# Graph layer on one core: sort groups of 112, 136 and 144 columns, unchecked offsets, and another dealing of the work over the edge turns

## Chip, cores and metric

One core of a Trainium2 chip runs the whole program. The metric is the device time of one execution in microseconds; lower is better. It is 1431.47 us before the change (median of 3 runs, 1430.27 to 1431.93).

## What is computed

A layer over 3125 nodes (25 tiles of 128 rows, 256 columns) and 50000 edges, all in fp32:

```
xn = layernorm(x)
g  = relu(segment_sum((xn @ w_gnn)[dst] * edge_weight[:, None], src, 3125))
a  = linear attention of layernorm(xn), 8 heads of 32, rank 4
m  = gelu(layernorm(a + xn) @ W1 + b1) @ W2 + b2 + (a + xn)        (256 -> 1024 -> 256)
y  = x + g + m
out = y + two of eight experts (silu-gated, hidden 682) of layernorm(y)
```

## The kernel before, in words

The edges come sorted by another index, so the kernel first sorts them by the tile of 128 rows that they are added to. An edge table of 464 tiles (58 turns of 8) is built in three **groups** of edge columns, `WIDTHS = (128, 128, 136)` (L30). A group is ranked (`edge_rank`, seven steps divided by `yield`: a one-hot, a scan along the columns, carries through TensorE, the tile that owns each table column, 25 placements, a tree of adds, integer splitting), then permuted by `sort_unit`, once for each four columns (L608, L610, L613 on VectorE build one-hots; 16 matmuls at L1292 gather the fields), and read out by `unpack`. Groups 0, 1 and 2 have 32, 32 and 34 such units and 152, 152 and 160 table columns (`ROOMS`).

**Before the turns.** TensorE folds weights (L1304 to L1318). ScalarE copies the bias products (L1054), takes the square root for the layernorm (L1042), and writes the normalised tiles (L1060). A loop over 13 pairs of node tiles on TensorE transposes them (L1332) and multiplies (L1342); its second product waits for `owners_known`, which VectorE sends at L588. From the fifth pair on each pass also takes one `sort_unit` of group 0. The rest of group 0 follows the loop. The support rows go to `support_scratch` by one DMA (L355). GpSimd clears the accumulator (L441) and from then on gathers 128 support rows per indirect DMA (L457), 464 in all, eight a turn, into a ring of three turns.

**The turns.** A turn has four slots; slot s handles edge tiles 2s and 2s+1. VectorE makes one-hots for the next turn (L716), loads the eight offsets of the turn from `edge_owner` to registers and checks each against its bounds (L855), and adds each product to its tile of `acc` (L865). ScalarE scales the one-hots (L1172); TensorE multiplies them with the gathered rows (L1499), at most two slots ahead of the adds. In the same slots a written schedule deals other work to every engine: the steps of `edge_rank` for groups 1 and 2 (`RANK_AT`), their sort units (`unit_slots`), and the **beats** of `mix` (attention, then the MLP in chunks of four tiles: L1453 up, L1464 down, L1438 transposes). `BEATS` holds pairs (slot, beats due by then), joined by straight lines; `mix` has 149 beats, of which the MLP is those from 36 on.

SyncE loads the expert weights behind the work that frees their space (L361), six loads from turn 38 on. GpSimd may gather a turn only when its group's table is ready.

**After the turns.** The router and its sort (L1524 to L1563, VectorE's L906 to L981), then 56 expert tiles (L1583, L1605), in which the change touches nothing.

Of the kernel before, what the change touches and what calls it, by code (L numbers as in the profile page):

```python
# [5 lines left out]
P = 128  # L6
NODES, C, EDGES = 3125, 256, 50000
KC = C // P
TT = -(-NODES // P)
# [8 lines left out]
FT = FF // P  # L18
# [10 lines left out]

WIDTHS = (128, 128, 136)  # L30
GROUPS = len(WIDTHS)
# [12 lines left out]
CH = 4  # L44
# [5 lines left out]
RANK_STEPS = 7  # L50
RANK_AT = [None, [2 * n for n in range(RANK_STEPS)], [28 + 4 * n for n in range(RANK_STEPS)]]
BEATS = ((0, 0), (54, 35), (138, 87), (212, 149))

def unit_slots():

    slots, first = {}, RANK_AT[1][-1] + 2
    for n in range(UNITS[1]):
        slots[first + n * 52 // UNITS[1]] = UNIT0[1] + n
    second = max(slots) + 3  # L60
    for n in range(UNITS[2]):
        slots[second + 2 * n] = UNIT0[2] + n
    return slots
# [13 lines left out]

def has_beat(s):
    return beats_before(s + 1) > beats_before(s)

def gps_layer(nc, x, src, dst, edge_w, w_gnn, wx_t, w_qkv, ln1_g, ln1_b, bx, w_o, b_o, ln2_g, ln2_b,
# [13 lines left out]
    with ctx:  # L96
# [53 lines left out]
        WIDE0 = spot[0]  # L150
        wide_area = area(FT * CH * P + KC * CH * P)
        hidT = wide_area[:, 0:FT * CH * P].rearrange("p (f n) -> p f n", f=FT)
        z2T = wide_area[:, FT * CH * P:].rearrange("p (k n) -> p k n", k=KC)
        W_MAX = max(WIDTHS)
# [238 lines left out]
        def _(pool):  # L393
# [40 lines left out]

            pool.wait_ge(fold_in, 16 * 6)
            for v in range(2):
                for k in range(KC):
                    pool.tensor_copy(vbc[:, v, k, :], vecs[:, 1 + v, k:k + 1].to_broadcast([P, P])) \
                        .then_inc(vectors_spread, 1)  # L440
            pool.memset(acc[:, 0:sup0], 0.0).then_inc(acc_zeroed, 1)  # L441
            pool.wait_ge(weights_in, 16 * 9)
# [75 lines left out]
        def _(dve):  # L518
# [35 lines left out]
            def edge_rank(g):  # L554
# [17 lines left out]
                nc.vector.tensor_reduce(owner_col[:, :], owner_oh[:, :, :], X, ALU.add).then_inc(owner_columns, 1)  # L572
                yield
                for k in range(K):
                    nc.vector.scalar_tensor_tensor(cumv[:, k, :], cumv[:, k, :], d[:, k:k + 1], ohv[:, k, :],
                                                   ALU.add, ALU.mult).then_inc(rank_placed, 1)
                    if k == K // 2:
                        yield
# [3 lines left out]
                while left > 1:  # L582
# [3 lines left out]
                    left -= n  # L586
                dve.wait_ge(owner_rows, g + 1)
                nc.vector.tensor_scalar(edge_owner[:, TILES0[g]:TILES0[g] + ROOMS[g]],  # L588
                                        B[RANK_BANK][0:1, 2 * P:2 * P + ROOMS[g]], float(K - 1), float(C),
                                        ALU.min, ALU.mult).then_inc(owners_known, 1)  # L590
                yield
# [253 lines left out]
            for i in range(TURNS):  # L845
# [5 lines left out]
                if i + 1 < TURNS:  # L851
# [4 lines left out]
                    edge_owner[0:1, i * HALF:(i + 1) * HALF], engines=[mybir.EngineType.DVE],  # L856
                    min_val=0, max_val=(TT - 1) * C)
                for m in range(4):
                    s = 4 * i + m
                    dve.wait_ge(edge_products, 2 * s + 2)  # L860
                    for k in range(2):
                        if 2 * s + k:
                            dve.wait_ge(acc_added, 2 * s + k)
                        part = acc[:, ds(offsets[2 * m + k], C)]
                        nc.vector.tensor_tensor(part, B[EDGE_BANKS[m % 2]][:, k * C:(k + 1) * C], part, ALU.add) \  # L865
                            .then_inc(acc_added, 1)
                    for g in (1, 2):
                        if s in RANK_AT[g]:
                            advance(ranking[g])
                    if s in UNIT_AT or s in UNPACK_AT:  # L870
                        advance(sorting)
                    if has_beat(s):
                        advance(mixing)
# [162 lines left out]
        def _(act):  # L1036
# [9 lines left out]
            for m in range(KC):  # L1046
                act.wait_ge(fold_products, m + 1)
                nc.scalar.activation(wraw[:, m, :], B[m][:, 0:QKV], ACT.Copy).then_inc(raw_copied, 1)
                for part, cols in ((wgx[:, m, C:QKV], slice(C, QKV)), (wfoldv[:, m, :], slice(0, C))):
                    nc.scalar.activation(part, B[m][:, cols], ACT.Identity, scale=vecs[:, 0, m:m + 1]) \  # L1050
                        .then_inc(folded, 1)
            act.wait_ge(bias_product, 1)
            for part, at in ((bqk[:, :], B[2][:, 0:QK]), (bv[:, :], B[3][:, 0:KC])):
                nc.scalar.activation(part, at, ACT.Copy).then_inc(biases_copied, 1)  # L1054
            square_root()

# [122 lines left out]
            for i in range(TURNS):  # L1179
                for m in range(4):  # L1180
                    if i + 1 < TURNS:
# [4 lines left out]
                        scale_tiles(i + 1, m)  # L1186
                    if has_beat(4 * i + m):
                        advance(mixing)
# [71 lines left out]
        def _(pe):  # L1260
# [88 lines left out]
            for r in range(PAIRS + 1):  # L1349
                if r < PAIRS:  # L1350
                    transpose_tokens(r)
                if r:
# [3 lines left out]
                    if r >= 5:  # L1356
                        sort_unit(done, 0)
                        done += 1
            for u in range(done, UNITS[0]):
# [129 lines left out]
            for i in range(TURNS):  # L1489
                for m in range(4):  # L1490
# [16 lines left out]
                    if s - 1 in UNIT_AT:  # L1507
                        advance(sorting)
                    if has_beat(s):
                        advance(mixing)  # L1510
# [177 lines left out]
```

## Time and profile before

| | |
|---|---|
| median of 3 runs | 1431.47 us |
| the profiled execution | 1431.95 us |
| its span, first to last instruction | 1430.1 us |
| TensorE, matmul | 1147.6 us busy (80%) |
| VectorE | 741.3 us (52%) |
| GpSimd | 686.4 us (48%) |
| ScalarE | 366.4 us (26%) |
| mean granted TensorE clock | 0.913 of 2.4 GHz |

### The profile page before, as it was taken

The numbers are of one execution on the slowest core, as the hardware profiler recorded it, in microseconds if no ns is written. First come the engines' busy times: TensorE is split into PE (matmuls) and PEld (weight loads), VectorE is DVE, ScalarE is ACT, GpSimd is POOL, SyncE is SP. The second block draws the span as 40 slices with busy tenths as digits, with TensorE's granted clock in tenths as the row PEclk, the third lists the DMA queues.
The fourth block names the chain that finished last, engine by engine and source line by source line (L and its number), as shares of the span: only waits on it lengthen the run. The fifth ranks groups of instructions, "written<-read, shape, count | busy, mean of one in ns | idle before, by whom it ended". The sixth has DMA issues, their size and how long they took to land.

```text
span 1430.1 us, 19985 instructions
## 1 busy us (share of the span) xinstructions
PE 1147.6 (80%) x5833; PEld 868.8 (61%) x5834; DVE 741.3 (52%) x1583; ACT 366.4 (26%) x954; POOL 686.4 (48%) x721
## 2 busy tenths in 40 slices
PE   3786548655587898788999876469999999999994
PEld 2565337544455666566766654257777777777773
DVE  8678785678866767675445345652222222222221
ACT  2521021111223242233343232602121221212120
POOL 5000876454455777676777772033333333433331
PEclk8899678877799999999999897779999999999997
DMA  6020232211223332235444656421212121211213
GB/s 210 1 93 8 78 91 85 61 47 59 59 62 76 96 89 86 85 91 86 135 133 135 244 181 119 194 88 30 33 30 36 29 36 30 33 33 30 36 26 104
DMA packets 52124, 113.70 MB, mean 80 GB/s; under 512 B 10918, under 2 KB 33702, under 8 KB 51366
## 3 DMA queue, kind: packets, MB, share of 16 engines
q0 software_dynamic: 33024, 75.53, 22.6%
q1 hardware_dynamic: 19032, 37.34, 7.5%
q8 instruction: 32, 0.52, 0.2%
q14 instruction: 36, 0.29, 0.1%
HBM read 95.54 MB, written 20.50 MB: 81 GB/s over the span
## 4 chain that ended last, share of the span: by engine, by line
PE 64%; DVE 22%; issue 5%; DMA 3%; DVEq 2%; POOL 2%; SPq 1%; ACT 0%; POOLq 0%; ACTq 0%
PE bank L1583 18%; PE bank L1605 10%; PE bank L1499 10%; PE bank L1292 6%; DVE W2R L865 5%; PE bank L1453 5%; PE bank L1464 5%; DVE R L613 5%; PE bank L1592 3%; DMA W2R<-support_scratch,shared 2%; PE bank L1342 2%; POOL W2R L457 2%; DVE R L608 2%; DVE R L610 2%; DVEq L855 2%
## 5 line engine op out<-in xcount | busy, mean ns | idle before, releaser
L457 POOL DMA_INDIRECT W2R<-support_scratch,shared x464 | 492.0, 1060 | 352.9 <-issue 125.8
L865 DVE TENSOR_TENSOR W2R<-bank,W2R 128x256 f32 x464 | 196.4, 423 | 267.7 <-PE bank L1499 181.3
L1499 PE MATMUL bank<-W2R,shared 128*128 128x256 f32 x928 | 265.4, 423 | 52.3 <-DMA W2R<-support_scratch,shared 22.9
L1583 PE MATMUL bank<-R,WM 128*128 x896 | 277.5, 452 | 0.3 <-issue 0.3
L1499 PEld LDWEIGHTS bank<-W2R,shared 128*128 128x128 f32 x928 | 189.4, 212 | 114.2 <-issue 42.3
L1172 ACT ACTIVATE shared<-shared 128x128 f32<-128x128 bf16 x464 | 146.5, 389 | 436.8 <-DVE shared L716 436.8
L1292 PE MATMUL bank<-R 128*128 128x152 bf16 (+1 forms) x1568 | 139.6, 243 | 106.7 <-DVE R L613 106.1
L1583 PEld LDWEIGHTS bank<-R,WM 128*128 128x128 f32 x896 | 166.1, 190 | 70.7 <-issue 1.9
L1292 PEld LDWEIGHTS bank<-R 128*128 128x128 bf16 x1568 | 116.6, 103 | 143.8 <-DVE R L613 128.9
L996 DVE TENSOR_TENSOR WM<-WM,bank 128x342 f32<-128x342 f32 x112 | 57.2, 511 | 248.9 <-ACT WM L1236 248.9
L1605 PE MATMUL bank<-W2R,WM 114*128 x672 | 154.4, 379 | 0.8 <-DVE WM L1005 0.8
L1605 PEld LDWEIGHTS bank<-W2R,WM 114*128 114x128 f32 x672 | 127.4, 190 | 26.5 <-issue 1.0
L1236 ACT ACTIVATE WM<-bank 128x342 f32<-128x342 f32 x112 | 51.0, 456 | 355.3 <-PE bank L1583 355.3
L613 DVE TENSOR_TENSOR R<-R 128x1024 bf16<-128x1024 bf16 x196 | 126.0, 684 | 0.0
L501 POOL DMA_INDIRECT sum_scratch<-WM,dst_ring x56 | 89.6, 1601 | 49.8 <-POOL dst_ring L498 45.3
L498 POOL COPY dst_ring<-shared 128x1 int32 (+1 forms) x56 | 10.2, 183 | 193.5 <-DVE WM L1012 191.1
L1464 PE MATMUL bank<-WM,R 128*128 128x256 f32 x400 | 98.6, 391 | 4.4 <-DVE M L828 4.4
L1453 PE MATMUL bank<-R,WM 128*128 128x512 f32 (+1 forms) x224 | 95.9, 553 | 0.1
L1464 PEld LDWEIGHTS bank<-WM,R 128*128 128x128 f32 x400 | 77.0, 196 | 17.1 <-DVE M L828 5.6
L1012 DVE TENSOR_SCALAR WM<-bank,shared 128x256 f32<-128x256 f32 x56 | 27.1, 484 | 100.4 <-PE bank L1605 100.4
L477 POOL DMA_INDIRECT WM<-normalised_scratch,src_ring x56 | 56.8, 1014 | 45.2 <-POOL src_ring L474 43.7
L1155 ACT ACTIVATE R<-bank,b 128x512 f32<-128x512 f32 (+1 forms) x56 | 35.9, 642 | 108.7 <-PE bank L1453 108.4
(253 smaller groups left out, 991.2 us busy)
## 6 DMA issues: line engine op xcount, KB each, us to landing
W2R<-support_scratch,shared POOLq DMA_INDIRECT x464, 2.8
W2R<-in_w_down SPq DMA_DIRECT2D x1, 5472.0 KB
R<-in_x SPq DMA_DIRECT2D x5, 640.0 KB, 8.8
support_scratch<-W2R SPq DMA_DIRECT2D x1, 3200.0 KB, 10.9
R<-in_w SPq DMA_DIRECT2D x2, 1600.0 KB, 10.9
sum_scratch<-M SPq DMA_DIRECT2D x5, 640.0 KB, 4.5
normalised_scratch<-M SPq DMA_DIRECT2D x1, 3200.0 KB, 15.6
out_rows_dram<-sum_scratch SPq DMA_DIRECT2D x1, 3125.0 KB, 12.0
```

The costliest lines, as they stand in the source:

```text
L457: pool.indirect_dma_start(gathered[:, n, :], None, support_d, bass.IndirectOffsetOnAxis(ap=tab_dst[:, col:col + 1].bitcast(u32), axis=0),) ...
L501: pool.indirect_dma_start(sum_d, bass.IndirectOffsetOnAxis(ap=dst_ring[:, s:s + 1].bitcast(u32), axis=0), y_ring[:, s, :], None, compute_o ...
L613: nc.vector.tensor_tensor(oh_f[:, i, :, :, :], oh_q[:, i, :, :].unsqueeze(1).to_broadcast([P, 4, P, 2]), fields[:, a + i, :, :].unsqueeze( ...
L865: nc.vector.tensor_tensor(part, B[EDGE_BANKS[m % 2]][:, k * C:(k + 1) * C], part, ALU.add) \
L996: nc.vector.tensor_tensor(h_ring[:, a, :], g_ring[:, a, :], B[2 * a + 1][:, 0:HH], ALU.mult) \
L1172: nc.scalar.activation(S[:, n, :], hits[:, i % 2, m, :, k], ACT.Copy, scale=tab_w[:, col:col + 1]) \
L1292: ins = mm(B[FIELD_BANKS[f // 2]][:, n:n + ROOMS[g]], oh_f[:, a, f, :, s], oh_j[:, a, :, s], start=opens and f % 2 == 0, stop=last and a = ...
L1453: ins = mm(B[UP_BANKS[f % 2]][:, 0:n * P], w1[:, k, f * P:(f + 1) * P], z2T[:, k, 0:n * P], start=(k == 0), stop=(k == KC - 1))
L1464: ins = mm(down[:, i * C:(i + 1) * C], hidT[:, f, (2 * h + i) * P:(2 * h + i + 1) * P], w2[:, f, :], start=(f == 0), stop=(f == FT - 1))
L1499: mm(B[EDGE_BANKS[m % 2]][:, k * C:(k + 1) * C], S[:, i % 2 * HALF + 2 * m + k, :], gathered[:, i % RING * HALF + 2 * m + k, :], start=Tru ...
L1583: ins = mm(B[part][:, 0:HH], exT_ring[:, s, k, :], R1[:, ds(e * (KC * W13) + (k * W13 + part * HH), HH)], start=(k == 0), stop=(k == KC - 1))
L1605: ins = mm(B[7][:, 0:C], hT_ring[:, f, :], w2_e[:, ds(e * (NHB * C) + f * C, C)], start=(f == 0), stop=(f == NHB - 1))
```

## The change

The widths become 112, 136 and 144, so the groups have 28, 34 and 36 units (98 in all, as before) and 136, 160 and 168 table columns (464 as before). In the loop over pairs TensorE takes three sort units a pass in place of one. The offsets are loaded without the check. The row of owners is read out of PSUM before the 25 placements, not after the tree. GpSimd clears the accumulator before it waits for the weights to fold; ScalarE takes the first square root before it waits for the bias product. The schedule of the turns is dealt anew: no beat before slot 20, 40 by slot 128, and 109 in the 100 slots up to 228.

```diff
-WIDTHS = (128, 128, 136)
+WIDTHS = (112, 136, 144)
...
-RANK_AT = [None, [2 * n for n in range(RANK_STEPS)], [28 + 4 * n for n in range(RANK_STEPS)]]
-BEATS = ((0, 0), (54, 35), (138, 87), (212, 149))
+FIRST_SLOT = [t // 2 for t in TILES0]
+RANK_AT = [None, [3 * n for n in range(RANK_STEPS)], [FIRST_SLOT[1] - 6 + 2 * n for n in range(RANK_STEPS)]]
+BEATS = ((0, 0), (20, 0), (128, 40), (228, 149))
...
-    slots, first = {}, RANK_AT[1][-1] + 2
-    for n in range(UNITS[1]):
-        slots[first + n * 52 // UNITS[1]] = UNIT0[1] + n
-    second = max(slots) + 3
-    for n in range(UNITS[2]):
-        slots[second + 2 * n] = UNIT0[2] + n
+    slots = {}
+    for g in range(1, GROUPS):
+        first, last = RANK_AT[g][-1] + 2, FIRST_SLOT[g] - 6
+        for n in range(UNITS[g]):
+            slots[first + n * (last - first) // UNITS[g]] = UNIT0[g] + n
     return slots
...
-def has_beat(s):
-    return beats_before(s + 1) > beats_before(s)
+def beats_at(s):
+    return range(beats_before(s), beats_before(s + 1))
...
+            pool.memset(acc[:, 0:sup0], 0.0).then_inc(acc_zeroed, 1)
             pool.wait_ge(fold_in, 16 * 6)
...
-            pool.memset(acc[:, 0:sup0], 0.0).then_inc(acc_zeroed, 1)
...
+                dve.wait_ge(owner_rows, g + 1)
+                nc.vector.tensor_scalar(edge_owner[:, TILES0[g]:TILES0[g] + ROOMS[g]],
+                                        B[RANK_BANK][0:1, 2 * P:2 * P + ROOMS[g]], float(K - 1), float(C),
+                                        ALU.min, ALU.mult).then_inc(owners_known, 1)
                 for k in range(K):
                     nc.vector.scalar_tensor_tensor(cumv[:, k, :], cumv[:, k, :], d[:, k:k + 1], ohv[:, k, :],
...
-                    min_val=0, max_val=(TT - 1) * C)
+                    min_val=0, max_val=(TT - 1) * C,
+                    skip_runtime_bounds_check_because="every owner is clamped to the last tile where it is computed")
...
-                    if has_beat(s):
+                    for _ in beats_at(s):
                         advance(mixing)
...
+            square_root()
             act.wait_ge(bias_product, 1)
             for part, at in ((bqk[:, :], B[2][:, 0:QK]), (bv[:, :], B[3][:, 0:KC])):
                 nc.scalar.activation(part, at, ACT.Copy).then_inc(biases_copied, 1)
-            square_root()
...
                     if r >= 5:
-                        sort_unit(done, 0)
-                        done += 1
+                        for u in range(done, min(done + 3, UNITS[0])):
+                            sort_unit(u, 0)
+                        done = min(done + 3, UNITS[0])
```

Counted from the two schedules: before, the units of group 1 stand at slots 14 to 64 and those of group 2 at 67 to 133; now at 20 to 60 and at 76 to 140. The ranking of group 2 moves from slots 28 to 52 to slots 62 to 74. Slots 64 to 128 hold 39 beats before and 24 now; the last MLP rows are added at slot 212 before and 228 now.

TensorE in the loop over pairs, before (L1332 transposes, L1342 token products, L1292 sort units):

```order
L1332 MATMUL bank<-ident,M 128x128 x4
L1342 MATMUL bank<-shared,R 128x320 x4
L1292 MATMUL bank<-R 128x152 x16
L1332 MATMUL bank<-ident,M 128x128 x4
L1342 MATMUL bank<-shared,R 128x320 x4
L1292 MATMUL bank<-R 128x152 x16
```

and now:

```order
L1333 MATMUL bank<-ident,M 128x128 x4
L1343 MATMUL bank<-shared,R 128x320 x4
L1293 MATMUL bank<-R 128x136 x48
L1333 MATMUL bank<-ident,M 128x128 x4
L1343 MATMUL bank<-shared,R 128x320 x4
L1293 MATMUL bank<-R 128x136 x48
```

Each pass takes 48 sort matmuls where it took 16, on 136 columns where there were 152; behind the loop 64 are left where there were 384.

VectorE at the start of the second turn, before (L737 and L738 are a beat of `mix`):

```order
L865 TENSOR_TENSOR W2R<-bank,W2R 128x256
L737 TENSOR_REDUCE probs<-R 128x200
L738 TENSOR_TENSOR R<-R,probs 128x25x32
L716 TENSOR_TENSOR shared<-iota,shared 128x1024
L855 TENSOR_LOAD shared
L855 ISA x16
L865 ISA
L865 TENSOR_TENSOR W2R<-bank,W2R 128x256
```

and now:

```order
L538 COPY rank_s<-R 128x25
L716 TENSOR_TENSOR shared<-iota,shared 128x1024
L855 TENSOR_LOAD shared
L866 ISA
L866 TENSOR_TENSOR W2R<-bank,W2R 128x256
```

The 16 register instructions of the check are gone from each of the 58 turns, and the beat has moved to a later slot.

## Rows read from the trace of the kernel before

**Rows 1.** Busy time by stretch: us from:to, length, PE PEld DVE ACT POOL, clock, DMA share, GB/s

```profile
147.95:233.70 85.75, 50.49 (x222) 38.46 (x221) 62.69 (x127) 17.58 (x46) 67.63 (x56) 0.68 0.29 86
233.70:429.80 196.10, 125.64 (x751) 99.67 (x751) 144.23 (x319) 36.24 (x101) 101.78 (x89) 0.82 0.21 59
429.80:626.60 196.80, 162.69 (x991) 120.73 (x991) 137.44 (x289) 58.41 (x161) 133.67 (x130) 1.00 0.31 87
626.60:883.50 256.90, 219.47 (x885) 163.59 (x883) 123.95 (x271) 90.14 (x253) 181.96 (x185) 0.93 0.51 139
883.50:956.00 72.50, 40.29 (x238) 28.12 (x239) 50.70 (x107) 28.31 (x57) 9.40 (x7) 0.77 0.47 172
...
654.60:791.80 137.20, 131.60 (x506) 95.08 (x507) 67.18 (x144) 59.71 (x161) 101.90 (x105) 0.99 0.47 125
```

**Rows 2.** The same stretches, VectorE's adds of L865 alone

```profile
147.95:233.70 85.75, 16.92 (x40) 0.68 0.29 86
233.70:429.80 196.10, 37.16 (x88) 0.82 0.21 59
429.80:626.60 196.80, 54.15 (x128) 1.00 0.31 87
626.60:883.50 256.90, 88.21 (x208) 0.93 0.51 139
```

**Rows 3.** Chain of waits, 25 to 50 us and 131 to 149 us: start, us, what

```profile
29.70 0.23 ACT ln L1042
```

```profile
133.68 1.34 PE bank L1292 x16
...
138.98 1.20 POOL W2R L457
```

**Rows 4.** Timeline, 18 to 64 us

```profile
22.41 2.27 DVE L643 TENSOR_SCALAR ln<-ln 128x25 f32<-128x25 f32 x1
...
47.94 4.49 PE L1342 MATMUL bank<-shared,R 128*128 128x320 f32 x8 [8.78 <-DVE shared L588]
...
52.69 2.32 PE L1342 MATMUL bank<-shared,R 128*128 128x320 f32 x8
```

**Rows 5.** Timeline of VectorE, 91 to 95.5 us

```profile
91.13 0.41 DVE L608 TENSOR_TENSOR R<-iota,R 128x512 bf16<-128x512 bf16 x1
...
93.18 0.42 DVE L608 TENSOR_TENSOR R<-iota,R 128x512 bf16<-128x512 bf16 x1
```

**Rows 6.** DMA issues: KB each, us from issue to landing

```profile
support_scratch<-W2R SPq DMA_DIRECT2D x1, 3200.0 KB, 10.9
```

**Rows 7.** Timeline of GpSimd and of VectorE, 155 to 164 us

```profile
155.95 0.95 POOL L457 DMA_INDIRECT W2R<-support_scratch,shared  x1 [0.30 <-issue]
157.21 6.53 POOL L457 DMA_INDIRECT W2R<-support_scratch,shared  x1 [0.30 <-issue]
```

```profile
156.17 6.81 DVE L532 TENSOR_TENSOR_SCAN R<-R 128x3200 f32<-128x3200 bf16 x1
```

**Rows 8.** The instructions of L855: duration ns min/median/max, first and last start

```profile
L855 DVEq FUSED_REGOPS  x464: 183/183/216, 140.0 to 872.2; - x155
L855 DVEq SEQ_ASSERT  x464: 23/23/41, 140.3 to 872.5; - x155
```

**Rows 9.** Timeline of TensorE, 705 to 722 us

```profile
717.90 1.03 PE L1499 MATMUL bank<-W2R,shared 128*128 128x256 f32 x4
718.77 1.88 PE L1453 MATMUL bank<-R,WM 128*128 128x512 f32 x4
720.48 1.03 PE L1499 MATMUL bank<-W2R,shared 128*128 128x256 f32 x4
```

**Rows 10.** Timeline of TensorE at a granted clock of 0.5, 373 to 378 us

```profile
374.62 2.21 PE L1292 MATMUL bank<-R 128*128 128x152 bf16 x16 [9.74 <-DVE R L613]
376.63 2.00 PE L1499 MATMUL bank<-W2R,shared 128*128 128x256 f32 x4
```

**Rows 11.** Chain of waits at the end of the turns

```profile
870.82 7.31 DMA W2R<-support_scratch,shared
```

More of the change, by code:

```diff
@@ L150, in gps_layer @@
         WIDE0 = spot[0]
-        wide_area = area(FT * CH * P + KC * CH * P)
+        wide_area = area(max(FT * CH * P + KC * CH * P, TT * max(WIDTHS) * 3 // 2))
         hidT = wide_area[:, 0:FT * CH * P].rearrange("p (f n) -> p f n", f=FT)
-        z2T = wide_area[:, FT * CH * P:].rearrange("p (k n) -> p k n", k=KC)
+        z2T = wide_area[:, FT * CH * P:FT * CH * P + KC * CH * P].rearrange("p (k n) -> p k n", k=KC)
         W_MAX = max(WIDTHS)
@@ L586, in edge_rank @@
                     left -= n
[L587 to L590, printed above, removed]
                 yield
@@ L1186, in _ @@
                         scale_tiles(i + 1, m)
-                    if has_beat(4 * i + m):
+                    for _ in beats_at(4 * i + m):
                         advance(mixing)
@@ L1508, in _ @@
                         advance(sorting)
-                    if has_beat(s):
+                    for _ in beats_at(s):
                         advance(mixing)
```

## The prediction, made before the changed kernel ran

> **What bounds the kernel now.** I read the stretches first [rows 1]. Their borders are VectorE's adds, two to a slot [rows 2]: 40, 88, 128 and 208 of them, so the turns split into slots 0 to 20, 20 to 64, 64 to 128 and 128 to 232. Every stretch has another limit.
>
> Up to the first add at 147.95 us the chain runs through VectorE [rows 3]: the square root at 29.70 us, placements and tree, the read of the owners that ends just ahead of 47.94 us [rows 4], then sort units until the last matmuls of group 0 at 133.68 us, and the first gather at 138.98 us. TensorE's second token product starts only behind the owners, 8.78 us idle [rows 4]; from there each pass takes one sort unit, although VectorE can make one in 2.05 us [rows 5].
>
> In slots 0 to 128 VectorE is busy 144 of 196 us and 137 of 197 us, and a further share of it is the offset check, which is not counted as busy: eight pairs of 183 + 23 ns with gaps, 0.275 us each, 2.2 us a turn [rows 8]. TensorE is at 64% and 83%. In slots 128 to 212 TensorE sets the pace: an edge slot starts 0.86 us after the one before it and a beat of the MLP takes 1.72 us [rows 9]. Behind slot 212 there are no beats left, and the gathers bound: one each 0.95 + 0.30 us [rows 7], 10.1 us a turn, and the last of them lands late [rows 11]. So GpSimd, which had slack everywhere before, is the floor of the tail. The stretch behind the turns is 546.5 us and keeps its work.
>
> **Terms of the sum.** It is made against the profiled execution, 1431.95 us (span 1430.1), which is 0.5 us above the median of the runs.
>
> *Up to the first add.* The clearing of the accumulator moves ahead, so L643, an operation on 25 columns, no longer takes 2.27 us beside it [rows 4], and the square root no longer waits for the bias product: the root comes some 4 us earlier. VectorE then adds one 0.3 us read of the owners, placements and tree on 112 columns instead of 128 (about 1 us less of some 11), and starts sort units at about 44 us instead of 49. The owners are known at about 33 us instead of 47.9, so the token products start about 12 us earlier: the fifth is done at about 49 us. From there nine passes, each 2.6 us of token work (2.32 us of products [rows 4] and the part of the transposes that shows) and three units. On TensorE that is 2.6 + 3 x 1.1 = 5.9 us (a unit's matmuls last 1.34 us in rows 3 when each waits for its one-hots, less in a row), on VectorE 3 x 2.0 = 6.0 us [rows 5]: I take 6.2 for the passing back and forth. 27 units are done at 103 us, the 28th at 104; nine readouts of 0.33 us bring the table to about 106 us. The last token product is in about 97 us, its copy at 98, and the store needs 10.9 us [rows 6]: 109. So the store, not the table, is late now. First gather at 109.9 instead of 138.98: **-29 us**. The b1 products (4.5 us) stand behind the last unit and end at about 108, under the store. Ends: -22, if the passes take 7 us; -33, if the store is overlapped better.
>
> *Slots 0 to 20.* 20 adds pairs, 5 one-hots and the ranking of group 1 come to some 53 us on VectorE, with no beats; gathers are needed up to number 44: 44 x 1.26 = 55, plus some 11 us of gathers that stand still beside ranking operations, the largest 6.53 us beside the scan [rows 7], less the 4 before slot 0. I take 62 instead of 85.75: **-24 us**.
>
> *Slots 20 to 64.* VectorE busy: adds 37.2 [rows 2], 11 one-hots 7.5, 34 units at 2.05 = 70, readout 3, beats 0 to 16 some 13, the first step of group 2's ranking 2: 132 us. Busy to elapsed was 196/144 = 1.36, and 1.24 once the check's uncovered 1.5 us a turn (2.2 less the 0.68 us one-hot that runs beside it) is out. The floor of the ratio is 1.12, the gaps around each add. With fewer heavy beats on TensorE in the way I take 1.2: 158 instead of 196.1, **-38 us** (ends 148 and 165).
>
> *Slots 64 to 128.* Adds 54.2, one-hots 11, 29 units 59.5, most of group 2's ranking 23.5, and beats 16 to 40, among them the 13 residual pairs, 26: 174 x 1.2 = 209 instead of 196.8, **+12 us** (ends 195 and 217).
>
> *Slots 128 to 232.* Nearly the whole MLP lies here now. TensorE: 44 up beats at 1.72 [rows 9], 50 down beats, eight matmuls of 256 columns for four of 512, that I take as equal, the small last chunk and the transposes 9: 170 us; 100 slots at 0.86: 86; seven sort units at 1.2: 8. Together 265 us. In the comparable stretch before, 654.6 to 791.8 us [rows 1], the schedule has 24 + 20 such beats, 60 slots and two transposes: 129 of 137.2 us, a ratio of 1.064. So 282 us, plus 5 us for the last four slots without beats and 1 to the border: 288 instead of 256.9, **+31 us** (ends 272, without any loss, and 305, at 1.13). What goes is the gathering floor of the tail: 26 turns at 10.1 us are 263 us, below 288, and GpSimd may run three turns ahead, so the late landing of rows 11 has cover.
>
> *Work at no cost.* The two added columns in the rooms of groups 1 and 2 (160 and 168) cost L610 and the matmuls a few hundredths of a microsecond a unit, inside the ratio. The weight loads move later: those behind the last residual from slot 198 to 217, the last from 212 to 228, close to the end of the turns. Their cover is the router, 72.5 us at a DMA share of 0.47 [rows 1]; were that gone, each microsecond of delay of the stored rows would be added. I take 0, ends 0 and +8.
>
> **Sum:** -29 - 24 - 38 + 12 + 31 = -48, so 1384 us. All ends together never fall on one side; half of them give 1362 and 1412.
>
> **A rule weighed.** The row shows a gather of 6.53 us that begins one microsecond into a scan of 6.81 us and ends with it [rows 7]. But in slots 64 to 128, with 32 sort units, 130 gathers were busy 133.67 us [rows 1], 1.03 each against 0.95 alone: about 0.3 us for a unit, not 2.05. The Trainium skill, page "SBUF — State Buffer", section "SBUF: two separate sides", says that a VectorE operation in a two-port mode holds a port pair that GpSimd shares for its whole length, so that descriptors of indirect DMAs cannot be written. Were it so for all of a sort unit, the denser units would bound the gathers; that is the second rival.
>
> **Rivals.**
> 1. *The passes starve* (9%). TensorE and VectorE take turns instead of overlapping, because only two units fit in the ring: 2.6 + 3 x 2.05 = 8.75 us a pass, 79 us for nine, the last product at about 119, the store at 130: prologue -8. For it: VectorE stops at the third unit while TensorE multiplies. Against: the ring holds 4 us of VectorE's work and the token work is 2.6. Time 1405.
> 2. *Sort units stop the gathers* (7%). 88 x 1.26 + 34 x 2.05 = 181 us in slots 20 to 64 and 161 + 59 + 7 = 227 in 64 to 128, 41 us over my terms: 1425. Against it stands the 1.03 us above.
> 3. *The clock falls in slots 20 to 128* (7%), the other side. The beats have gone and TensorE is less busy there, 55 to 65% of the time. Granted was 0.82 at 64% busy and 1.00 at 83% [rows 1]. At half clock a unit takes 2.21 and a slot 2.00 us [rows 10] instead of 1.34 and 1.03 [rows 3, 9]. Slots 20 to 64: 44 x 2.0 + 34 x 2.21 + 20 for the attention products = 183; slots 64 to 128: 128 + 64 + 35 = 227; at the same 1.2, since TensorE then leads: 220 and 272, or 125 us more: 1509. It makes the kernel slower once more than two fifths of this comes. The Trainium skill, page "TensorE: Matmul & The Clock Gate", section "What's actually happening", has the clock at one of two levels by how busy TensorE was of late, which would halve it there; the rows had the upper level most of the time at a similar load.
> 4. *The dealing only moves time* (12%): slots 0 to 232 take their 735.5 us as before, since what the first half gains the second gives back, and only the prologue counts: 1403.
> 5. *The check is not removed*: the order of instructions shows it gone, so no chance.
>
> **Chances.** My forecast 65%; rivals 9, 7, 7 and 12%. The range 1362 to 1412 holds the forecast's own ends and rivals 1 and 4; outside lie rivals 2 and 3 and the combined ends. A difference of 0.2%, about 3 us, is what a measurement of this kernel can tell from none. Faster by more: 0.88. Within: 0.04, from rival 2 with a slower tail. Slower: 0.08, rival 3 and a little of late weight loads.
>
> **What would show it.** First gather near 110 us, with the landing of the support store ahead of it and not the last readout; nine passes of about 6.2 us with 48 sort matmuls each; no SEQ_ASSERT; slot 20 near 181, slot 64 near 339, slot 128 near 548, last add near 835 us; in the last hundred slots TensorE busy over 90% at clock 1.0, and gathers that wait for buffers, not the reverse. The prediction is wrong if slots 20 to 128 take over 385 us, or if the last stretch takes over 305.

## The result, and the profile after

The changed kernel takes 1381.86 us (median of 4 runs, 1379.60 to 1384.02) and the kernel before 1431.31 us in the same session: a ratio of 0.966, 95% interval 0.964 to 0.968. The forecast was 1384. The profiled execution took 1380.29 us, its span is 1378.5.

The stretches of the changed kernel, at the same borders as [rows 1] (first add, slots 20, 64 and 128, last add, end of the router). Columns: us from:to, length, busy time and instructions of PE, PEld, DVE, ACT, POOL, granted clock, DMA share, GB/s.

```profile
119.70:182.20 62.50, 33.62 (x90) 22.32 (x90) 43.80 (x97) 9.78 (x32) 50.45 (x40) 0.69 0.28 82
182.20:341.40 159.20, 111.36 (x845) 92.26 (x844) 129.13 (x267) 35.16 (x103) 102.64 (x95) 0.90 0.35 79
341.40:541.20 199.80, 134.60 (x800) 103.49 (x800) 165.20 (x364) 46.73 (x137) 153.93 (x138) 0.89 0.30 91
541.20:832.00 290.80, 276.17 (x1179) 204.56 (x1176) 138.79 (x296) 110.44 (x286) 184.10 (x187) 0.98 0.47 124
832.00:904.00 72.00, 40.47 (x237) 27.93 (x237) 50.31 (x107) 28.25 (x57) 9.39 (x7) 0.77 0.47 173
```

The adds alone (now L866) confirm the borders, with 40, 88, 128 and 208 of them as in [rows 2]:

```profile
119.70:182.20 62.50, 16.95 (x40) 0.69 0.28 82
182.20:341.40 159.20, 37.05 (x88) 0.90 0.35 79
341.40:541.20 199.80, 53.89 (x128) 0.89 0.30 91
541.20:832.00 290.80, 88.05 (x208) 0.98 0.47 124
```

Term by term, in microseconds:

| stretch | before | forecast | after | change |
|---|---|---|---|---|
| up to the first add | 147.95 | 119 | 119.7 | -28.2 |
| slots 0 to 20 | 85.75 | 62 | 62.5 | -23.3 |
| slots 20 to 64 | 196.1 | 158 | 159.2 | -36.9 |
| slots 64 to 128 | 196.8 | 209 | 199.8 | +3.0 |
| slots 128 to the last add | 256.9 | 288 | 290.8 | +33.9 |
| behind the turns | 546.6 | 546.5 | 546.5 | 0 |

The chain of waits at the start (start, us, what) shows the store of the support, not the table, as what the first gather waits for:

```profile
97.50 1.14 PE bank L1343 x4
...
98.98 0.28 ACT W2R L1077
...
99.28 11.26 DMA support_scratch<-W2R
...
110.82 1.19 POOL W2R L457
```

Its ends were forecast at 98, 109 and 109.9. TensorE's timeline shows two passes of the loop over pairs, 6.42 us apart (64.35 to 70.77), each with 48 sort matmuls on L1293; 6.2 was forecast:

```profile
64.35 1.26 PE L1293 MATMUL bank<-R 128*128 128x136 bf16 x16 [0.62 <-DVE R L613]
...
65.89 2.32 PE L1343 MATMUL bank<-shared,R 128*128 128x320 f32 x8
68.04 2.10 PE L1293 MATMUL bank<-R 128*128 128x136 bf16 x32
70.77 1.26 PE L1293 MATMUL bank<-R 128*128 128x136 bf16 x16 [0.62 <-DVE R L613]
```

The turn's own line L855 has nothing left but the load of the offsets:

```profile
L855 DVEq TENSOR_LOAD <-shared x58: 591/596/842, 111.0 to 819.0; - x58
```

The end of the turns is where the profile does not look as forecast. From 740 us on the chain of waits runs through GpSimd and the landings of gathers:

```profile
740.91 1.40 POOL W2R L457
...
788.59 0.96 POOL W2R L457
789.85 10.02 DMA W2R<-support_scratch,shared
799.91 1.15 PE bank L1501 x4
...
810.00 16.46 DMA W2R<-support_scratch,shared
826.51 3.80 PE bank L1501 x8
```

A landing that took 7.31 us before [rows 11] takes 16.46 us now, and TensorE waits for it. Why GpSimd's lead there is too short for it stands in the waits of 540 to 835 us (engine, line, what it waited for, us in total, times, longest):

```profile
POOL W2R L457 <- issue: 51.8, 170, 0.3
POOL W2R L457 <- DVE shared L635: 25.2, 1, 25.2
...
PE bank L1501 <- DMA W2R<-support_scratch,shared: 8.9, 4, 5.3
```

L635 ends the readout of the last group's table, at 593.8 us. GpSimd stood still for 25.2 us until it came; from there 168 gathers at the 1.26 us of [rows 7] take 212 us, and 593.8 + 212 = 806, close to the 810.00 of the last issue. TensorE is done with the tiles before the last four at about 821 us, 11 us behind that issue. So GpSimd still has a lead, of some 11 us, and a landing of 16.46 us is more than it covers: TensorE waits 5.3 us at the last one and 8.9 us for landings in all.

### The profile page after: what moved, and what is told of

The parts are those of the page before. It is cut to its first block, busy times and chain, and to the rows that moved or that the text cites. A ratio compares the mean times of both kernels' runs of the same rounds, so it can differ in the third digit from the quotient of the medians.

```text
span 1378.5 us, 19055 instructions
## 1 busy us (share of the span) xinstructions
PE 1134.5 (82%) x5833; PEld 861.7 (63%) x5834; DVE 738.8 (54%) x1583; ACT 366.2 (27%) x954; POOL 691.0 (50%) x721
## 4 chain that ended last, share of the span: by engine, by line
PE 61%; DVE 21%; POOL 7%; issue 5%; DMA 4%; DVEq 1%; POOLq 0%; ACT 0%
PE bank L1585 19%; PE bank L1607 10%; PE bank L1501 8%; POOL W2R L457 7%; PE bank L1293 6%; DVE W2R L866 5%; PE bank L1455 4%; DVE R L613 4%; PE bank L1466 4%; PE bank L1594 3%; DMA W2R<-support_scratch,shared 2%; DVE R L608 2%; DVE R L610 1%; PE bank L1343 1%; DVE R L579 1%
## 5 line engine op out<-in xcount | busy, mean ns | idle before, releaser
L457 POOL DMA_INDIRECT W2R<-support_scratch,shared x464 | 498.0, 1073 | 286.7 <-issue 130.4
L866 DVE TENSOR_TENSOR W2R<-bank,W2R 128x256 f32 x464 | 195.9, 422 | 235.2 <-PE bank L1501 201.2
L1501 PE MATMUL bank<-W2R,shared 128*128 128x256 f32 x928 | 268.5, 424 | 50.4 <-DMA W2R<-support_scratch,shared 38.7
L1293 PE MATMUL bank<-R 128*128 128x168 bf16 (+2 forms) x1568 | 136.2, 241 | 93.6 <-DVE R L613 93.1
L1293 PEld LDWEIGHTS bank<-R 128*128 128x128 bf16 x1568 | 114.8, 101 | 128.8 <-DVE R L613 117.3
L1466 PE MATMUL bank<-WM,R 128*128 128x256 f32 x400 | 94.8, 382 | 0.8 <-DVE M L828 0.7
```

Of the source, the lines that this page charges most:

```text
L457: pool.indirect_dma_start(gathered[:, n, :], None, support_d, bass.IndirectOffsetOnAxis(ap=tab_dst[:, col:col + 1].bitcast(u32), axis=0),) ...
L1293: ins = mm(B[FIELD_BANKS[f // 2]][:, n:n + ROOMS[g]], oh_f[:, a, f, :, s], oh_j[:, a, :, s], start=opens and f % 2 == 0, stop=last and a = ...
L1466: ins = mm(down[:, i * C:(i + 1) * C], hidT[:, f, (2 * h + i) * P:(2 * h + i + 1) * P], w2[:, f, :], start=(f == 0), stop=(f == FT - 1))
L1501: mm(B[EDGE_BANKS[m % 2]][:, k * C:(k + 1) * C], S[:, i % 2 * HALF + 2 * m + k, :], gathered[:, i % RING * HALF + 2 * m + k, :], start=Tru ...
```

## The experiments

All are timed against the kernel before on the same chip; there it took 1427.77 us (runs e1 to e4), 1430.41 (e5 to e8) and 1433.94 (e9 to e12), so ratios are compared, not times. A difference of ratios is given in microseconds of the 1431 that the kernel before takes. The last three columns are starts in the profiled execution; "table 2" is the last operation of the readout of group 2's table.

| run | edit | median us | ratio (95%) | first gather | table 2 | last add |
|---|---|---|---|---|---|---|
| before | none | 1431.31 | 1 | 139.0 | 651.6 | 882.5 |
| changed | the whole change | 1381.86 | .966 (.964 to .968) | 110.8 | 593.8 | 831.0 |
| e1 | checked again | 1432.95 | 1.003 (1.001 to 1.005) | 110.5 | 646.4 | 885.8 |
| e2 | one unit a pass | 1389.6 | .971 (.968 to .975) | 116.4 | 605.7 | 842.9 |
| e3 | table 2 earlier | 1374.68 | .961 (.959 to .964) | 110.6 | 575.0 | 824.4 |
| e4 | rows spread | 1368.84 | .958 (.954 to .961) | 108.5 | 595.6 | 821.3 |
| e5 | before, unchecked | 1398.52 | .979 (.975 to .983) | 138.4 | 621.5 | 848.2 |
| e6 | old widths | 1381.06 | .966 (.964 to .968) | 121.6 | 602.8 | 827.6 |
| e7 | beats earlier | 1394.95 | .974 (.971 to .977) | 110.9 | 618.7 | 845.2 |
| e8 | e3 and e4 | 1372.5 | .960 (.958 to .962) | 111.2 | 572.0 | 822.1 |
| e9 | e4, 50 beats by slot 128 | 1373.45 | .959 (.956 to .962) | 107.9 | 597.9 | 822.3 |
| e10 | e4, 30 beats by slot 128 | 1382.52 | .965 (.962 to .968) | 111.0 | 586.2 | 832.6 |
| e11 | square root late | 1387.92 | .968 (.965 to .972) | 115.1 | 602.3 | 840.4 |
| e12 | before, rows spread | 1431.87 | .999 (.996 to 1.001) | 141.4 | 661.0 | 884.8 |

**The check: e1 and e5.**

```diff
-                    min_val=0, max_val=(TT - 1) * C,
-                    skip_runtime_bounds_check_because="every owner is clamped to the last tile where it is computed")
+                    min_val=0, max_val=(TT - 1) * C)
```

e1 puts the check back into the changed kernel, e5 takes it alone out of the kernel before.

> The changed kernel with the check of the offsets put back, nothing else. Theory A, my prediction's: in slots 20 to 128 VectorE sets the pace and the check's uncovered 1.5 us a turn comes back for 27 turns, so slots 20 to 128 take some 40 us more, the table of the last group is ready some 40 us later and the whole is slower by 35 to 45 us, about 1420. Theory B: the check mostly lies in waits for TensorE, and only what the chain of the kernel before showed for it, 2% of the span, comes back: 15 to 28 us, 1397 to 1410. Theory C: no cost, within 3 us of 1382.

> The kernel before with the offsets loaded without the check, nothing else. The check put back into the changed kernel cost 54 us, as much as the whole change gives. Theory A (the check is worth the same everywhere): 2.0 us a turn in slots 0 to 128, 45 to 55 us faster, so that prologue and dealing together bring nothing. Theory B (the terms of my prediction): the tail of the kernel before is bound by gathers, and in slots 64 to 128 TensorE stands at 83%, so only the 15 to 35 us come that VectorE led, 1393 to 1413, and the rest is the prologue's. Theory C: under 10 us.

With the check back, the whole gain is gone (1.003): 0.037 of ratio, 53 us, more than any of e1's theories allowed. Its removal alone is worth 0.021, 30 us, within theory B of e5. So everything else in the change brings +0.003 with the check in place, the removal alone -0.021, and both -0.034: together they bring more than the sum of their parts. The stretches say where. Slots 64 to 128 of e1, and then of e5:

```profile
359.00:591.90 232.90, 148.94 (x804) 115.29 (x803) 166.13 (x365) 47.67 (x139) 156.14 (x140) 0.82 0.26 79
```

```profile
405.50:596.80 191.30, 161.54 (x988) 120.08 (x987) 136.08 (x290) 57.70 (x158) 134.90 (x128) 1.00 0.32 89
```

VectorE's counted work is 166 us in e1 and 165 in the changed kernel, yet the same slots take 232.9 and 199.8 us: 33.1 us over 16 turns, 2.07 us a turn, nearly all of the 2.2 us of [rows 8]. In e5 the same removal gives back 196.8 - 191.3 = 5.5 us, 0.34 a turn, where TensorE is busy 161.5 us at full clock, 84% of the stretch, and VectorE 136. The chain of waits agrees: in slots 64 to 128 the check's own instructions hold 8.5% of it in e1, 19.8 us, and 1.9% in the kernel before, 3.7 us. In the other three stretches the check is worth much the same in either dealing, 22 us in e1 and 28 in e5 (whose stretches take 77.0, 181.1 and 252.2 us), so nearly all of the interplay lies in these slots. I read this as VectorE not being alone in setting the pace there before, while the new dealing packs VectorE in slots 64 to 128, where each of its microseconds counts.

There is one rival. The granted clock is 0.82 in e1 where it is 0.89 in the changed kernel, and TensorE is busy 14.3 us longer with the same matmuls, so part of the 33.1 us could be the clock's. TensorE's two main lines hold about 57 us of the chain there in e1 and 60 in the changed kernel, which speaks against it; the two were not separated by a run.

**Three units a pass, the widths, the square root: e2, e6, e11.**

```diff
-                        for u in range(done, min(done + 3, UNITS[0])):
-                            sort_unit(u, 0)
-                        done = min(done + 3, UNITS[0])
+                        sort_unit(done, 0)
+                        done += 1
```

```diff
-WIDTHS = (112, 136, 144)
+WIDTHS = (128, 128, 136)
```

```diff
-            square_root()
             act.wait_ge(bias_product, 1)
...
                 nc.scalar.activation(part, at, ACT.Copy).then_inc(biases_copied, 1)
+            square_root()
```

> The changed kernel with one sort unit a pass instead of three in the loop over pairs. Theory A: the passes shrink to 3.7 us, the store lands near 94 us, but 19 units at 2.0 us follow the loop, so the readout ends at about 39 + 82 + 3 = 124 us and the first gather is at 125 instead of 110.8: slower by 13 to 15 us, 1396. Theory B: units two and three of a pass cost TensorE as much as they save and the first gather stays at 111 to 115: within 4 us of 1382.

> The changed kernel with groups of 128, 128 and 136 columns, everything else as changed. My sum: 4 more units at 2.0 us ahead of the turns and 16 columns more to rank, 1 us: the 27 units of the passes end as before, five are left instead of one, readout at about 117 us, first gather at 118 to 121 instead of 110.8. In the turns 4 units fewer, 8 us of VectorE's work times 1.2. Theory A: the two cancel within 6 us: 1376 to 1388 on the scale of the changed kernel. Theory B: the narrow first group is worth its full 8 us because the turns are bound by gathers behind the last table anyway: 1386 to 1392.

> The changed kernel with one small edit undone: ScalarE takes the square root after the copies of the biases, as in the kernel before, and so after the wait for bias_product. Theory A (the chain of before had ScalarE L1042 at 29.70, the wait for the square root held VectorE's first sort step): first gather 3 to 6 us later than 110.5, ratio .968 to .970. Theory B (the prologue's start is bound by transfers and the passes, the place of the root is nothing): first gather within 1 us of 110.5, ratio .966 plus or minus .002.

e2: the table is late again (115.2 us) and the first gather comes 5.6 us later; with what it loses behind that, the ratio is 0.0055 higher, 8 us, between its two theories. e6: the first gather comes 10.8 us later, but 29 sort units and not 34 stand in slots 20 to 64, which are 16.7 us shorter (142.5 against 159.2), and the ratio is the same, as theory A has it. The widths have moved time and gained none. e11: the copies end at 29.93 us and the root starts behind them, as in [rows 3]:

```profile
29.64 0.22 ACT bqk L1055
...
29.95 1.28 ACT L1043
31.23 0.01 issue
31.24 0.23 ACT ln L1043
```

The first gather is 4.3 us later (115.1 against 110.8). That is theory A. Later stretches of that execution are no shorter. The ratio is 0.0024 higher, 3.5 us, but its interval overlaps that of the changed kernel, so the gather is shown to be later and the time is not shown to be longer. So of the 28 us up to the first gather the root carries 4, the widths 11 and the grouping of the passes 6 more; the rest, some 7 us, is left to the earlier read of the owners and what else moved, by difference only: that part wasn't tried alone, and parts undone one by one need not add up where store and table take turns in being late.

**The end of the turns: e3, e7, e4, e8.** e3 finishes the units of group 2 eight slots earlier, e7 moves beats forward, to 87 by slot 138 as in the kernel before:

```diff
-        first, last = RANK_AT[g][-1] + 2, FIRST_SLOT[g] - 6
+        first, last = RANK_AT[g][-1] + 2, FIRST_SLOT[g] - (6 if g == 1 else 14)
```

```diff
-BEATS = ((0, 0), (20, 0), (128, 40), (228, 149))
+BEATS = ((0, 0), (20, 0), (76, 30), (138, 87), (212, 149))
```

e4 changes which rows the gathers of empty places fetch. The table of a group has more places than edges; in an empty one all fields are 0, so it fetches row 0 with weight 0. e4 gives an empty place the number of its own partition instead, by two operations more in each readout (e8 is e3 and e4 together):

```diff
+                link(nc.vector.tensor_scalar(a, B[FIELD_BANKS[0]][:, 256:256 + n], 0.0, tile_col[:, 0:1], ALU.is_equal,
+                                             ALU.mult))
+                link(nc.vector.tensor_tensor(tab_dst[:, at:at + n], tab_dst[:, at:at + n], a, ALU.bitwise_or))
```

> The changed kernel with the units of group 2 packed into slots 76 to 132 instead of 140, so that its table is read out 8 slots earlier. Theory G: the last stretch is bound by gathers, from the readout of that table on (596 us): 168 x 1.26 = 212 us, plus the late landing of the last ones, 16 us. Then the 25 us wait of GpSimd before that table goes or nearly goes, and the last add comes 8 to 20 us earlier, until TensorE's own 276 us of work in that stretch bound it: 1362 to 1374. Theory T: the last stretch is bound by TensorE alone and the time stays within 4 us of 1382, though the wait of GpSimd has gone.

> The changed kernel with beats dealt as 30 by slot 76, 87 by slot 138 and 149 by slot 212, so more of the MLP in slots 76 to 138. Theory G (the end is the last table's readout plus 168 gathers and their landing): whatever is added ahead of slot 142 delays that readout. 35 more beats of 1.72 us lie ahead of it, of which the idle time of TensorE in slots 64 to 128, 33% of 200 us, can hide a part: the readout comes 15 to 40 us later and the end with it, 1395 to 1420. Theory T (TensorE's sum decides, wherever the beats lie): within 6 us of 1382. Theory L (beats late are bad): faster by more than 6 us.

> The changed kernel with two more VectorE operations in each readout, which give every table place that holds no edge the row number of its partition instead of row 0. Packets of the last 8 to 12 gathers of each group, which fetch row 0 for all or nearly all partitions, took 730 to 850 ns in the trace of the changed kernel against 210 ns elsewhere. Theory R: it is the one row that makes them slow. Then all packets take 200 to 240 ns, the landing that ends the turns drops from 16.5 us to about 3 us, and the kernel is faster by 8 to 20 us: 1362 to 1374. Theory W: it is the weight loads that fill the queues, packets at the ends of the groups stay at 700 ns or more and the time stays within 3 us of 1382.

> Both edits that were faster by themselves: the empty table places spread over the rows (10 us faster) and the table of group 2 read out 8 slots earlier (4 to 5 us faster). Theory G: they act on the same floor, the last gather, and behind it TensorE's own sum of 276 us in the last stretch takes over: less than the 15 us of both together, 1364 to 1368 on this chip's scale. Theory S: independent, 1362 or below.

e3: the table comes 18.8 us earlier, the wait for L635 is gone from the list of waits, TensorE waits for no landing, and the last add comes 6.6 us earlier, a little less than theory G's 8. The intervals of the two ratios only just touch. The last stretch is now TensorE's, 267 of 274 us at full clock:

```profile
551.10:825.00 273.90, 267.25 (x1114) 197.83 (x1111) 130.35 (x279) 110.05 (x286) 181.36 (x186) 1.00 0.47 127
```

e7 is the test from the other side. It takes 46 us of TensorE's work out of the last stretch, and the end does not come earlier but 14.2 us later, with the table at 618.7 us:

```profile
348.20:570.80 222.60, 183.12 (x988) 133.97 (x988) 166.80 (x359) 65.05 (x170) 157.50 (x141) 0.91 0.28 83
570.80:846.00 275.20, 230.18 (x966) 168.44 (x963) 131.74 (x288) 93.11 (x257) 181.00 (x186) 0.93 0.49 130
```

TensorE is at 84% there, and waits 40.6 us for landings where the changed kernel waits 8.9:

```profile
PE bank L1501 <- DMA W2R<-support_scratch,shared: 40.6, 19, 7.5
```

618.7 + 212 us of gathers = 831, the last issue is at 832.0, and the last landing and adds bring 845. That is theory G.

e4 leaves the table where it was (595.6 for 593.8) and issues its last gather no earlier (811.0 for 810.0), and yet its last add comes 9.7 us earlier; its last stretch is 10.4 us shorter. So what it gains is the landings' time and not GpSimd's. The queue of the gathers in the 15 us up to the last landing of each (queue: packets, MB, share of 16 engines), first of the changed kernel from 811 us on, then of e4 from 800 us on:

```profile
DMA packets 415, 1.73 MB, mean 115 GB/s; under 512 B 135, under 2 KB 135, under 8 KB 382
q0 software_dynamic: 382, 1.01, 85.1%
```

```profile
DMA packets 791, 2.69 MB, mean 179 GB/s; under 512 B 259, under 2 KB 259, under 8 KB 736
q0 software_dynamic: 720, 1.95, 39.8%
```

382 packets take 0.851 x 16 x 15 = 204 us of engine time, 0.53 us each; 720 take 95.5 us, 0.13 each, with the same share of small ones. The instruction stream of the gathers is the same; only the addresses differ. The weight loads are still there, so theory W is out. TensorE then waits 1.0 us for landings in all, is busy 97% of the last stretch (here to 1 us behind the last add), and the clock stays full:

```profile
542.00:822.30 280.30, 272.66 (x1178) 202.06 (x1175) 139.47 (x298) 110.17 (x286) 183.18 (x187) 1.00 0.39 124
```

e8 is no better than e4 (theory G): both edits take away the same wait, and behind it stands TensorE's work, which neither shortens.

**Where the beats belong, without the late landing: e9 and e10.** Both are e4 with one number changed.

```diff
-BEATS = ((0, 0), (20, 0), (128, 40), (228, 149))
+BEATS = ((0, 0), (20, 0), (128, 50), (228, 149))
```

> Both readout operations of the spread rows, and 50 beats instead of 40 by slot 128. In e4_spread TensorE was busy 99.95 of 100 us from 600 on and 118.1 of 121.3 us to the last add (bound by its own work), and in slots 64 to 128 only 135.0 of 202.7 us. Theory T (the room that TensorE has in slots 64 to 128 is free): ten beats of about 2.6 us (279.4 us for 109 beats in the last stretch) leave the end, slots 64 to 128 lengthen by at most 5: last add 8 to 20 us earlier than e4_spread, median 1350 to 1361 on its scale, ratio .945 to .953. Theory V (slots 64 to 128 are a chain of VectorE and TensorE, each waiting for the other, and a beat put there lengthens it by what it takes off the end, as e7_beats_early did from 28 beats): slots 64 to 128 at 210 us or more, last add within 4 us of e4_spread's 821.3, median 1365 to 1372, ratio .955 to .960.

> The same spread rows, with 30 beats instead of 40 by slot 128. Theory T: the ten beats are added to the end, at 2.6 us each, slots 20 to 128 shorten by at most 5: last add 840 or later, ratio .970 or more. Theory V: slots 20 to 128 are 15 to 25 us shorter and the last stretch as much longer: last add within 6 us of 821.3, ratio .955 to .962; also the table of the last group comes earlier (readout before 585).

The slots 64 to 128 and the last stretch of e9, and then of e10:

```profile
337.90:548.50 210.60, 146.49 (x854) 112.21 (x854) 166.27 (x365) 53.37 (x151) 157.60 (x141) 0.90 0.30 88
548.50:822.30 273.80, 259.99 (x1114) 191.31 (x1111) 135.56 (x294) 104.02 (x276) 184.54 (x186) 0.99 0.40 126
```

```profile
327.20:531.00 203.80, 135.17 (x839) 108.95 (x838) 160.02 (x353) 40.73 (x132) 159.15 (x143) 0.87 0.31 93
531.00:832.60 301.60, 283.65 (x1197) 208.51 (x1195) 145.33 (x315) 118.25 (x299) 183.10 (x185) 0.99 0.36 113
```

Counted from the schedule, six of e9's ten beats come into slots 64 to 128 and four into slots 20 to 64. Measured against e4, slots 64 to 128 are 7.9 us longer, though TensorE still has 64 us of idle time there with them, slots 20 to 64 are no longer, and 6 us come off the end: the last add moves by 1 us, as theory V has it. I read this as TensorE's idle time in slots 64 to 128 lying inside a chain in which VectorE and TensorE wait for each other's sort units, so that it is no room; that was not tried apart. e10 fits neither theory whole: slots 20 to 64 are 15.7 us shorter as V has it, slots 64 to 128 are not, the last stretch is 22 us longer, and the last add comes 11 us later, less than T's 19. So 40 and 50 beats end alike and 30 is worse. e4 has the lowest ratio of the study, 0.0083 below the changed kernel, 12 us; its interval overlaps those of e8 and e9.

**The same row in the kernel before: e12.**

> The kernel before with the spread rows of e4 alone. Its gathers 144 to 148, 296 to 300 and 452 to 460 have packets of 400 to 790 ns in place of 210, and its last landings took 7.5 and 7.3 us (rows 11). Theory R (one row that all 128 partitions fetch is what makes those landings late): all packets under 270 ns, last landing under 4 us, last add 4 to 10 us earlier, median 1421 to 1427, ratio .993 to .997. Theory N (in the kernel before the turns end by TensorE's and VectorE's own work): last add within 2 us, ratio .998 to 1.001, packets short nevertheless.

Theory N, nearly (the last add moved by 2.3 us where it had "within 2"). The packets of 4096 bytes are all short now, and the last landing, of 7.31 us in [rows 11], is one of 2.7, in e12's chain of waits:

```profile
875.29 0.95 POOL W2R L457
...
879.07 2.69 DMA W2R<-support_scratch,shared
881.80 1.15 PE bank L1502 x4
```

But the last add comes at 884.8 against 882.5 us, and the ratio includes 1. The last stretch is 4.6 us shorter; slots 64 to 128 are 4.1 longer and the first gather 2.4 later. Two operations more in a readout are some 0.7 us each time. In slots 64 to 128 the granted clock was 0.98 for 1.00 and TensorE busy 3.3 us longer, in an execution on another chip; what the rest of this is stays open. The ratio allows a gain of 0.4% at most, so the cure is not shown to pay in the kernel before.

## Why the prediction was right or wrong

**Up to the first add** the term held within a microsecond, with its mechanism: the store is late, by the passes of 6.42 us. Inside it small misses cancel: the sort units begin at 45.91 us for 44, each of the passes takes 0.2 more than forecast, and the fifth product is done at about 46 for 49. e2 shows the grouping worth only 5.6 us there: with one unit a pass the passes are shorter, and the units left over are made beside the store.

**Slots 0 to 20 and 20 to 64** held: 62.5 and 159.2 for 62 and 158. VectorE's busy time in 20 to 64 was forecast as 132 and is 129.1, the ratio of elapsed to busy as 1.2 and is 1.23. e1 gives 5.4 and 12.4 us of these to the check. The check's uncovered share was taken as 1.5 us a turn throughout; it came out as 1.1 in slots 20 to 64 and 2.07 in slots 64 to 128.

**Slots 64 to 128**: +12 forecast, +3.0 measured. The ratio was right (199.8 / 165.2 = 1.21). The term that was too large is the busy time, 174 against 165.2. The beats came to some 22 to 24 us for 26. The rest is mostly that the durations of single operations were added up: in this stretch they come to 181 us and overlap, so that the engine is busy 165.2.

**Slots 128 to the last add**: +31 forecast, +33.9 measured, and here a step failed: "GpSimd may run three turns ahead, so the late landing of rows 11 has cover". It may, but it can do so only once the table is there. The ring allows three turns; the readout at 593.8 us, 25.2 us late for GpSimd, cut the lead, and from there its 1.26 us a gather ran nearly level with TensorE to the end. The three turns of cover, some 30 us, were some 11, and the landing had grown to 16.46. e4 (9.7 us, by short landings with the same lead) and e3 (6.6 us, by a table and a last gather 19 and 9 us earlier) each take the wait away, and then TensorE's own work sets the end, as forecast: 280 us, where the forecast's bare sum was 282. The near hit of 288 is thus partly luck: TensorE's 280 with some 10 us of a wait that was excluded came close to 282 with an allowance of 6. TensorE was busy 95% of that stretch, over the 90% named as a sign, at a clock of 0.98; "gathers that wait for buffers, not the reverse" is a sign that failed: at its end TensorE waits for the gathers.

**Weight loads and the router** cost nothing: 546.5 us behind the last add, as before.

**The rivals.** *The passes starve*: no, 6.42 us a pass and not 8.75. *Sort units stop the gathers*: a gather takes 102.64 / 95 = 1.08 us in slots 20 to 64 and 153.93 / 138 = 1.12 in 64 to 128, against 0.95 alone: under 0.2 us lost a gather, and the stretch did not end by it. By the page "SBUF — State Buffer" of the Trainium skill, section "SBUF: two separate sides", a VectorE operation in a two-port mode holds off the descriptors for its whole length. These two rows do not show that for a sort unit, whose operations are all TENSOR_TENSOR: a unit of 2 us costs GpSimd well under a microsecond. *The clock falls*: granted were 0.90 and 0.89 at TensorE 70 and 67% busy, where rival 3 needed 0.5. *The dealing only moves time*: no, slots 0 to the last add take 712.3 us for 735.5. But it would have been right, and more than right, with the check in place: in e1 they take 767.5, and the dealing, the widths and the passes together are worth nothing (1.003), even with the first gather 28 us earlier. Without the check they gain 0.013, 19 us. *The check is not removed*: it was removed, as line L855 shows.

What the prediction never said is that the two halves of its sum depend on each other. It took the check off as a smaller ratio, 1.2 for 1.36, in stretches that it had already refilled, so the interplay was in its numbers and not in its words.

## What to carry to other kernels

A schedule that packs one engine and an edit that unloads the same engine must be timed together: here 30 us for the check alone, nothing for all the rest alone, 49 us for both. A ring that lets a queue run ahead gives only as much cover as the queue has had time to build up: look for its last long wait, and add the queue's own pace from there to the end. Pad an index table with different rows where its last transfers stand on the critical path: in these kernels a padding index that is the same everywhere made the last transfers of each table the slowest ones.

## What was unexpected of the hardware

Gathers in which all or nearly all of the 128 partitions fetch one and the same row are slow. A row is 1024 bytes, 256 values in fp32; the DMA records have 32 packets of 4096 bytes for a gather, so a packet carries four rows. Mean time of these packets, in ns, by the number of the gather (in fours); all others lie between 163 and 312, but for one of 398 in the kernel before:

```
before           148: 577   296: 608   300: 789   452: 463   456: 771   460: 738
changed          124: 729   128: 850   132: 785   284: 493   288: 583   292: 684
                 452: 758   456: 789   460: 847
e4, e12          none over 250
```

The slow ones are the last of each table (it ends at gather 136, 296 and 464 now), where the places are empty. With other rows they take what all the others take. Whether one shared row is what costs, or row 0 itself, was not separated: e4's edit changes both. An estimate from these numbers says why the landings pile up: at 800 ns a packet a gather holds all sixteen engines for 32 x 0.8 / 16 = 1.6 us, and the next is issued after 1.26. In the kernel before the last three fours average 657 ns, 1.3 us a gather, which fits its shorter last landing. Why they are shorter there stays open. In the kernel before the effect cost nothing measurable (e12).
